# Four segments of 512, 128, 64 and 80 columns in place of three of 448, 224 and 112 in a graph network's second aggregation

## The chip, the cores and the metric

The kernel runs on one core of a Trainium2 chip. The metric is the time of one execution on the device in microseconds (us); a kernel's figure is the median of its runs. The engines are TensorE (PE in the profile; PEld is its loading of weights), VectorE (DVE), ScalarE (ACT), GpSimd (POOL) and SyncE (SP). Each has its own queue of instructions and works through it in order; they wait for each other by semaphores, and for DMAs in the same way.

## The reference, cut to what matters

There are 6250 nodes with 256 features and 100,000 edges. Two blocks follow one another, each a graph layer and a feed-forward layer with a residual connection and a layer norm. The edges arrive sorted by `dst`, not by `src`.

```python
# first graph layer: sums of neighbours' rows by dst
msgs = edge_w[:, None] * x[edge_src]
x_neigh = jax.ops.segment_sum(msgs, edge_dst, num_segments=N)
out = x @ w_self.T + x_neigh @ w_neigh.T           # then divided by its norm
# feed-forward: a shared network and 4 experts, the best 2 of each node
# second graph layer: sums of edge features by src
sums = jax.ops.segment_sum(edge_attr, src, num_segments=n)
counts = jax.ops.segment_sum(jnp.ones((edge_attr.shape[0],), edge_attr.dtype), src, num_segments=n)
edge_attr_agg = sums / jnp.maximum(counts, 1.0)[:, None]
h = jax.nn.relu(jnp.concatenate([x, edge_attr_agg, u[batch]], axis=1) @ W1 + b1)
# feed-forward: 8 experts, the best 2 of each node
```

## The kernel before, in words

The edges are padded to 784 columns of 128. Four columns of edges, 512 in all, are a *run*. Nodes stand in 49 tiles of 128 rows. A sum by node is made of *items*: an item is one run against one tile. VectorE compares the 512 keys of the run with the 128 rows of the tile (a one-hot of 128x512), TensorE multiplies the four 128x128 parts of it with the rows of the run into PSUM, and VectorE adds the result to the tile's sum. A run of sorted edges touches few tiles, so a sorted list of R runs needs at most R + 48 items; the kernel always works through that many.

*First aggregation, by `dst`.* GpSimd gathers rows of normalised node features from DRAM with indirect DMAs, one a column (line 343, 784 of them), into a ring of `SLOTS` = 7 runs. Before it fills a slot again it waits until the products that read it are done (lines 339 and 340). ScalarE weighs the rows of a run (408), VectorE makes the one-hots (563), TensorE the products (673), and VectorE adds them (575). Beside it, ScalarE counts the edges of each node tile by `src` in every segment (`source_count`, 394 to 399, 50 times). After 96 items (`FIRST`) the loop stops: VectorE and TensorE turn these counts into start positions and item tables, one segment after the other (592 to 603 and `item_tables`, 487; TensorE's part is 679 to 685). Then the loop goes on and ranks, in 13 rounds of 8 items, four of 52 buckets a round: a mask, a scan in each segment and a predicated copy (`ranks`, 607 to 618). The outcome is `pos`, the place of every edge in an order by `src` within its segment.

*Scatter.* Behind its last gather, in the same queue, GpSimd writes the edges' features to DRAM in that order, with an indirect DMA for each of the 784 columns (356, then 920), at most four of them on the way. SyncE loads the features in bursts of 28 columns (299, 875). A segment is a range of columns that is sorted by itself; when all its columns have landed, it can be read.

*Dense block.* While the scatter goes on, TensorE, VectorE and ScalarE do the products of the first graph layer and its experts.

*Second aggregation, by `src`.* After the dense block, ScalarE loads runs of a segment from the sorted edges (1041), up to 16 ahead; VectorE and TensorE make items of them as above (one-hot 1373, products 1205, addition 1382). Only ScalarE waits for the scatter, once a segment (1048 to 1050). Its loops go by rounds of 16 items (`STEP4`), and a loop begins at the round in which the segment's first item lies:

```python
ITEMS4 = tuple((c1 - c0) // RUN + NT - 1 for c0, c1 in SEGMENTS)
ITS4_FROM = tuple(sum(ITEMS4[:n]) // STEP4 for n in range(len(SEGMENTS)))
# ScalarE, L1048
for n in range(len(SEGMENTS)):
    for turn in range(TURNS):
        act.wait_ge(s_sca[turn], LANDED[n][turn])
    with act.Fori(ITS4_FROM[n], (ITS4_FROM + (ITS4,))[n + 1]) as it:
        loads(it)
```

Then come the second graph layer and its eight experts, which need the finished sums; a barrier of all engines stands ahead of them.

Of the kernel before, what the change touches and what calls it, by code (L numbers as in the profile page):

```python
# [15 lines left out]
NC = -(-E // (P * RUN)) * RUN  # L16
# [23 lines left out]
NI_A = 248  # L40
assert NI_A % 8 == 0 and FIRST % 8 == 0 and UNTIL % 8 == 0
assert RUNS + NT - 1 <= NI_A <= NI4
SEGMENTS = ((0, 448), (448, 672), (672, NC))
ITEMS4 = tuple((c1 - c0) // RUN + NT - 1 for c0, c1 in SEGMENTS)
NL = sum(ITEMS4)
ITS4 = NL // STEP4
ITS4_FROM = tuple(sum(ITEMS4[:n]) // STEP4 for n in range(len(SEGMENTS)))
assert ITS4 * STEP4 + HALF4 == NL and max(ITEMS4) <= IJ * P
# [74 lines left out]
def build(nc, a, out):  # L123
    ctx = ExitStack()
    def sb(name, shape, dt=f32, scope=None):
        if scope is not None:
            return scope.take(shape, dt)
        return ctx.enter_context(nc.sbuf_tensor(name, shape, dt))
# [4 lines left out]
    with ctx:  # L133
# [79 lines left out]
        if True:  # L213
# [23 lines left out]
            item_f = sb("item_f", [P, IJ], f32, ph)  # L237
            cum = sb("cum", [P, 1 + len(SEGMENTS), NB + 1], f32, ph)
            cnt = sb("cnt", [P, len(SEGMENTS), NB], f32, ph)
            starts = sb("starts", [P, NB + 1], f32, ph)  # L240
# [14 lines left out]
            sev_q = sb("sev_q", [P, IJ], i32, ph)  # L255
            base = sb("base", [P, len(SEGMENTS), NRANK], f32, ph)
            bnum = sb("bnum", [P, NRANK], f32, ph)
# [22 lines left out]
            with nc.Block() as block:  # L280
# [79 lines left out]
                def _(act):  # L360
# [32 lines left out]
                    def source_count(b):  # L393
                        act.wait_ge(s_const, 1)
                        act.wait_ge(s_cnt2, b + 1)
                        for n, (c0, c1) in enumerate(SEGMENTS):
                            last = nc.scalar.activation(junk2[:, c0:c1], src_f[:, c0:c1], ACT.Sign, scale=-1.0, bias=thr_h[:, ds(b, 1)],
# [1744 lines left out]
```

## Time and profile before

| | |
|---|---|
| median of 3 runs | 3171.64 us (3166.49 to 3179.81) |
| the profiled execution | 3179.43 us, span 3177.7 us |
| PE, DVE, ACT, POOL busy | 78%, 45%, 30%, 58% of the span |
| second aggregation's one-hots (L1373) | first at 1755.6, last at 2220.5 us |
| VectorE's waits for its loads | 150.5 us, 3 times, the longest 82.5 us |

The profile is of one execution. Times in its views count from the span's start. "L343" is line 343 of the kernel. A group shows how often an instruction ran, its mean duration and the idle time ahead of it, with what ended that. In a timeline, the bracket at a row's end is the engine's idle time before it and what released it; "issue" means nothing that the profile shows. In a table of stretches, "(x111)" counts the instructions, and the numbers behind are the granted clock of TensorE (1.00 is 2.4 GHz, 0.50 is 1.2 GHz), the busy share of the DMA engines, and GB/s.

### The profile page before, as it was taken

Reading aid. Unit: us, or ns where it says so; the run is one execution under the profiler, and the core shown is the slowest. Engines: PE = TensorE matmul, PEld = TensorE weight load, DVE = VectorE, ACT = ScalarE, POOL = GpSimd, SP = SyncE. Lnnn points to the kernel's source line nnn. Section 1 sums busy time; section 2 is a strip of 40 time slices with the busy share of each in tenths; the row PEclk is TensorE's granted clock in tenths of the full one; section 3 lists DMA queues with packets and bytes.
Section 4 is the critical chain, followed back from the end, with each engine's and each line's share of the span. In section 5 each row is a group of like instructions: output and inputs, shape, how many; then the busy total and the mean of one; then the engine's idle time right before and its main releaser. Section 6 shows DMA issues by size and latency. Waiting matters only on the chain. (4 is left out here: it accounts for less than half of the span.)

```text
span 3177.7 us, 48200 instructions
## 1 busy us (share of the span) xinstructions
PE 2488.2 (78%) x11785; PEld 1961.3 (62%) x11786; DVE 1430.2 (45%) x3684; ACT 951.0 (30%) x2290; POOL 1837.5 (58%) x1901
## 2 busy tenths in 40 slices
PE   0555665666667589999998890919998999999998
PEld 0334444544445456666665890919567888888898
DVE  6322223878873233343343890819585222222222
ACT  4766333333333233443433000000452111111122
POOL 4777777777777677777777767772155222322222
PEclk9878777788888789999999995969899999999999
DMA  6333334333333321212222761725476444444464
GB/s 216 98 104 104 104 104 125 104 104 105 104 103 104 92 66 63 72 63 73 73 72 82 198 175 51 211 86 134 158 245 196 115 108 117 116 118 104 115 181 136
DMA packets 218733, 373.32 MB, mean 117 GB/s; under 512 B 49205, under 2 KB 147358, under 8 KB 217631
## 3 DMA queue, kind: packets, MB, share of 16 engines
q0 software_dynamic: 82928, 157.51, 19.2%
q1 hardware_dynamic: 77916, 154.55, 14.8%
q10 hardware_dynamic: 57812, 60.35, 6.8%
q8 instruction: 33, 0.54, 0.1%
q14 instruction: 44, 0.36, 0.0%
HBM read 290.56 MB, written 81.71 MB: 117 GB/s over the span
## 5 line engine op out<-in xcount | busy, mean ns | idle before, releaser
L920 POOL DMA_INDIRECT sorted_edges<-arena x768 | 744.3, 969 | 303.2 <-issue 225.0
L343 POOL DMA_INDIRECT arena<-xn_rows,arena x784 | 749.6, 956 | 249.2 <-issue 228.1
L673 PE MATMUL psum<-arena 128*128 x1984 | 614.6, 475 | 343.8 <-ACT arena L408 323.2
L673 PEld LDWEIGHTS psum<-arena 128*128 128x128 f32 x1984 | 461.1, 240 | 497.3 <-issue 415.3
L408 ACT ACTIVATE arena<-arena 128x256 f32<-128x256 f32 x784 | 333.9, 496 | 567.5 <-DMA arena<-xn_rows,arena 567.5
L1205 PE MATMUL psum<-arena,acc 128*65 128x128 f32 x2720 | 316.5, 278 | 161.3 <-DVE arena L1373 161.2
L1205 PEld LDWEIGHTS psum<-arena,acc 128*65 128x65 f32 x2720 | 301.4, 140 | 176.2 <-DVE arena L1373 166.1
L1373 DVE SCALAR_TENSOR_TENSOR arena<-psum,acc 128x512 f32<-128x512 f32 x340 | 252.7, 744 | 168.2 <-DMA acc<-sorted_edges 150.5
L1804 PE MATMUL psum<-arena,xr 128*128 x1344 | 299.1, 381 | 2.0 <-DVE xr L2034 2.0
L1791 PE MATMUL psum<-xr 128*128 128x256 f32 x1344 | 299.4, 381 | 0.9 <-DVE xr L2028 0.9
L575 DVE TENSOR_TENSOR acc<-acc,psum 128x256 f32 x248 | 103.2, 416 | 405.8 <-PE psum L673 405.5
L1791 PEld LDWEIGHTS psum<-xr 128*128 128x128 f32 x1344 | 257.0, 191 | 36.7 <-DVE xr L2028 1.3
L1804 PEld LDWEIGHTS psum<-arena,xr 128*128 128x128 f32 x1344 | 253.2, 191 | 35.4 <-issue 2.4
L1573 POOL DMA_INDIRECT out_y_dram<-xr,acc x84 | 130.9, 1558 | 217.9 <-ACT xr L1682 204.8
L563 DVE SCALAR_TENSOR_TENSOR arena<-psum,arena 128x512 f32<-128x512 f32 x252 | 187.8, 746 | 49.6 <-issue 40.7
L2034 DVE TENSOR_SCALAR xr<-psum,arena 128x256 f32<-128x256 f32 x168 | 73.4, 479 | 230.9 <-PE psum L1791 229.1
L1633 ACT ACTIVATE arena<-ident,rcount 128x128 f32<-128x128 f32 x49 | 15.0, 387 | 494.3 <-PEq L844 484.3
L1120 PE MATMUL psum<-arena 128*128 128x512 f32 (+1 forms) x336 | 158.1, 636 | 0.0
L1558 POOL DMA_INDIRECT dispatched<-acc,arena x98 | 94.7, 966 | 105.4 <-DVE arena L1928 60.3
L1682 ACT ACTIVATE xr<-xr,acc 128x256 f32<-128x256 f32 x84 | 42.6, 508 | 348.5 <-DVE xr L2040 348.5
L2040 DVE TENSOR_TENSOR xr<-psum,acc 128x256 f32<-128x256 f32 x84 | 35.7, 424 | 218.9 <-PE psum L1804 218.9
L1568 POOL COPY acc<-acc 128x18 f32<-128x18 f32 x43 | 8.7, 203 | 216.9 <-DVE xr L2028 210.8
(320 smaller groups left out, 3203.9 us busy)
## 6 DMA issues: line engine op xcount, KB each, us to landing
xr<-in_f_W_dram SPq DMA_DIRECT2D x63, 1024.0 KB, 5.1
acc<-sorted_edges ACTq DMA_DIRECT2D x340, 132.0 KB
arena<-in_attr_dram SPq DMA_DIRECT2D x28, 924.0 KB, 5.2
arena<-xn_rows,arena POOLq DMA_INDIRECT x784, 2.8
sorted_edges<-arena POOLq DMA_INDIRECT x784
arena<-hidden_parts SPq DMA_DIRECT2D x7, 1792.0 KB, 8.4
arena<-dispatched SPq DMA_DIRECT2D x42, 265.0 KB, 2.8
arena<-in_f_W_dram SPq DMA_DIRECT2D x8, 1024.0 KB, 12.0
```

Source lines behind the costliest of these rows:

```text
L343: pool.indirect_dma_start(out=rows[:, c, :], out_offset=None, in_=xn_d, in_offset=bass.IndirectOffsetOnAxis(ap=idx[:, c:c + 1], axis=0)).t ...
L408: last = nc.scalar.activation(row, row, ACT.Copy, scale=w_c[:, ds((it * SLOTS + u) * RUN + c, 1)])
L563: nc.vector.scalar_tensor_tensor(hot[:, u, :, :], iota_p.unsqueeze(1).to_broadcast([P, RUN, P]), tile_b0[:, ds(i, 1)], dst_c[:, ds((run - ...
L575: nc.vector.tensor_tensor(there, there, psum[:, bank(u), 0:D], ALU.add).then_inc(s_acc, 1)
L673: last = nc.tensor.matmul(psum[:, bank(u), 0:D], hot[:, u, c, :], rows[:, ds(slots[k] + c, 1), :].squeeze(1), start=c == 0, stop=c == RUN - 1)
L920: pool.indirect_dma_start(out=edges_d, out_offset=bass.IndirectOffsetOnAxis(ap=pos_i[:, c:c + 1], axis=0), in_=stage[:, q % 2, c % SC, :], ...
L1120: last = nc.tensor.matmul(psum[:, b + m % 3, 0:w], w1[:, j, m, :], yT[:, j, columns(c)], start=j == 0, stop=j == 1)
L1205: last = nc.tensor.matmul(psum[0:EA + 1, bank4(u), 0:P], rows4[:, u, c, 0:EA + 1], hot4[:, u % RING, c, :], start=c == 0, stop=c == RUN - 1)
L1373: nc.vector.scalar_tensor_tensor(hot4[:, u % RING, :, :], iota4.unsqueeze(1).to_broadcast([P, RUN, P]), tile_b[:, ds(it * STEP4 + u, 1)], ...
L1573: pool.indirect_dma_start(out=out["y"], out_offset=bass.IndirectOffsetOnAxis(ap=wide_meta[:, u, h, 0:1].bitcast(i32), axis=0), in_=wide_y[ ...
L1791: last = nc.tensor.matmul(psum[:, 1 + m // 2, m % 2 * W:(m % 2 + 1) * W], wide_w[:, u, c, m * P:(m + 1) * P], wide_xT[:, c, :], start=c == ...
L1804: last = nc.tensor.matmul(psum[:, 5 + h, 0:D], wide_hT[:, m, h * P:(h + 1) * P], fw2[:, ds(e, 1), m, :].squeeze(1), start=m == 0, stop=m = ...
```

## The change

One line: the bounds of the segments.

```diff
-SEGMENTS = ((0, 448), (448, 672), (672, NC))
+SEGMENTS = ((0, 512), (512, 640), (640, 704), (704, NC))
```

`NC` is 784. The items of the segments were 160, 104 and 76, in all 340; they are 176, 80, 64 and 68, in all 388. Everything that loops over the segments now runs four times.

VectorE, at the stop after item 96: the third table is smaller, and behind its copy into the list (L602) a fourth begins.

```order
-L602 CAST arena<-psum 1x2x76
+L602 CAST arena<-psum 1x2x64
+L593 COPY arena<-psum 128x51
+L595 TENSOR_TENSOR arena<-psum,arena 128x50
+L597 TENSOR_SCALAR arena<-arena 128x50
+L489 CAST arena<-arena 128x51
+L490 TENSOR_SCALAR arena<-arena 128x51
+L491 TENSOR_TENSOR arena<-arena 128x50
```

The fourth table has the same 21 instructions as the others, most of which wait for the one before; TensorE does its turn into a row (L652) once more.

VectorE, in the ranking loop behind the tables: the scans of one bucket (L613), between the mask and the predicated copy.

```order
 L613 ISA
-L613 SCALAR_TENSOR_TENSOR arena<-psum,arena 128x448
+L613 SCALAR_TENSOR_TENSOR arena<-psum,arena 128x512
 L613 ISA
-L613 SCALAR_TENSOR_TENSOR arena<-psum,arena 128x224
+L613 SCALAR_TENSOR_TENSOR arena<-psum,arena 128x128
 L613 ISA
-L613 SCALAR_TENSOR_TENSOR arena<-psum,arena 128x112
+L613 SCALAR_TENSOR_TENSOR arena<-psum,arena 128x64
+L613 ISA
+L613 SCALAR_TENSOR_TENSOR arena<-psum,arena 128x80
```

The same 784 columns are scanned in four instructions for three.

ScalarE, at the start of the second aggregation: the list of items is longer, and there is one loop of loads more.

```order
-L1032 DMA acc<-item_rows 128x340
-L1033 DMA acc<-item_rows 2x340
+L1032 DMA acc<-item_rows 128x388
+L1033 DMA acc<-item_rows 2x388
+L1051 UNCONDITIONAL_BRANCH
+L1051 ISA
+L1036 TENSOR_LOAD acc
+L1040 REGISTER_ALU
+L1041 ISA
+L1041 DMA acc<-sorted_edges 128x264
```

The loops now cover rounds 0 to 11, 11 to 16, 16 to 20 and 20 to 24 of 16 items each, in place of 0 to 10, 10 to 16 and 16 to 21; four items stand behind the last round in both. GpSimd's instructions are the same as before.

## Rows read from the trace of the kernel before

**Rows 1.** The page: GpSimd's busy tenths in 40 slices; the group of gathers.
```profile
POOL 4777777777777677777777767772155222322222
...
L343 POOL DMA_INDIRECT arena<-xn_rows,arena x784 | 749.6, 956 | 249.2 <-issue 228.1
```

**Rows 2.** Stretches of the second aggregation, one-hots (L1373): start:end, length, busy (count), clock, DMA.
```profile
1750.00:1909.00 159.00, 118.82 (x160) 0.97 0.68 186
...
1989.00:2082.00 93.00, 71.39 (x96) 0.96 0.77 218
...
2142.00:2228.00 86.00, 62.47 (x84) 0.94 0.50 132
```

**Rows 3.** Timeline, last scatter to last addition: start, length, engine, line, operation.
```profile
2137.18 0.97 POOL L920 DMA_INDIRECT sorted_edges<-arena  x1 [0.30 <-issue]
...
2143.05 0.75 DVE L1373 SCALAR_TENSOR_TENSOR arena<-psum,acc 128x512 f32<-128x512 f32 x1 [63.73 <-DMA acc<-sorted_edges]
...
2223.12 0.28 DVE L1382 TENSOR_TENSOR acc<-acc,psum 65x128 f32 x1 [0.21 <-DVE acc L1382]
```

**Rows 4.** Stretches of the tail: PE, PEld, DVE, ACT, POOL busy (count), clock, DMA.
```profile
2143.00:2149.00 6.00, 5.15 (x24) 5.15 (x25) 5.45 (x13) 0.00 (x0) 6.00 (x2) 0.50 0.79 206
2160.00:2200.00 40.00, 39.83 (x358) 38.62 (x357) 37.72 (x87) 0.00 (x0) 2.78 (x1) 1.00 0.59 153
```

**Rows 5.** Timeline of the tables: last addition, second and third segment's copy, first products.
```profile
517.92 0.42 DVE L575 TENSOR_TENSOR acc<-acc,psum 128x256 f32 x1 [3.96 <-PE psum L673]
...
527.76 0.21 DVE L593 COPY arena<-psum 128x51 f32<-128x51 f32 x1
...
534.49 0.21 DVE L593 COPY arena<-psum 128x51 f32<-128x51 f32 x1
...
542.92 16.98 PE L673 MATMUL psum<-arena 128*128 x64 [2.17 <-issue]
```

**Rows 6.** Timeline behind the tables: a run weighed, and the next gather.
```profile
547.98 1.70 ACT L408 ACTIVATE arena<-arena 128x256 f32<-128x256 f32 x4 [7.13 <-DMA arena<-xn_rows,arena]
549.27 0.95 POOL L343 DMA_INDIRECT arena<-xn_rows,arena  x1 [2.05 <-issue]
```

**Rows 7.** Timeline at the first products of the kernel.
```profile
104.59 16.00 PE L673 MATMUL psum<-arena 128*128 x64 [5.73 <-DVE arena L563]
...
109.17 0.96 POOL L343 DMA_INDIRECT arena<-xn_rows,arena  x1 [4.40 <-PE psum L673]
```

**Rows 8.** Stretches, scatters of line 920 alone: POOL busy (count), clock, DMA.
```profile
1756.00:1908.00 152.00, 107.22 (x111) 0.98 0.69 189
1909.00:1985.00 76.00, 55.15 (x58) 0.51 0.16 50
1990.00:2080.00 90.00, 59.86 (x63) 0.97 0.78 221
2082.00:2137.00 55.00, 41.78 (x44) 0.53 0.08 26
```

**Rows 9.** VectorE's scans by form, to 1150 us; one bucket's three in the timeline.
```profile
L613 DVE TENSOR_TENSOR_SCAN arena<-psum,arena 128x224 f32<-128x224 f32 x52 | 34.2, 657 | 0.0
...
L613 DVE TENSOR_TENSOR_SCAN arena<-psum,arena 128x112 f32<-128x112 f32 x52 | 22.0, 424 | 0.0
...
554.66 2.07 DVE L613 TENSOR_TENSOR_SCAN arena<-psum,arena 128x448 f32<-128x448 f32 x3
```

**Rows 10.** Stretches of the first aggregation, columns as in rows 4.
```profile
375.00:400.00 25.00, 16.16 (x48) 11.74 (x49) 5.53 (x10) 8.62 (x21) 19.03 (x20) 0.80 0.36 105
575.00:600.00 25.00, 18.46 (x61) 15.05 (x62) 22.80 (x34) 8.62 (x21) 18.91 (x21) 0.73 0.35 104
```

**Rows 11.** Waits, 700 to 800 us: total, times, longest.
```profile
DVE acc L575 <- PE psum L673: 11.4, 5, 3.5
```

**Rows 12.** Timeline of ScalarE: a segment's count, and the next weighing.
```profile
204.31 0.37 ACT L397 ACTIVATE arena<-arena 128x112 f32<-128x112 f32 x1
...
206.73 1.70 ACT L408 ACTIVATE arena<-arena 128x256 f32<-128x256 f32 x4 [1.96 <-DMA arena<-xn_rows,arena]
```

## The prediction

> **What bounds the kernel now.** I read the page's strip of slices first, then the gathers and scatters of GpSimd (POOL), then the three stretches of the second aggregation, and last the table stage of the first one, because the change adds work there.
>
> GpSimd works without a hole until the end of the scatter: 784 gathers of the first aggregation, each taking (749.6 + 249.2) / 784 = 1.274 us with the idle time before it, and then 784 scatters of edge columns into `sorted_edges` [rows 1]. That queue is the clock of the first 2140 us. The second aggregation reads what is scattered, so it starts each segment when that segment's last column has landed. It ran 160, 96 and 84 one-hot items in three stretches [rows 2]. The last 84 are what matters: the last scatter was issued at 2137.18, the first one-hot behind it began at 2143.05, after 63.73 us of idle time, and the last addition began at 2223.12 [rows 3]. Nothing before 2137 in the second aggregation is on the path, as VectorE and TensorE wait for the scatter anyway. Two quantities set the end: when the scatter ends, and how many items are left then.
>
> **The tail, a gain.** By columns, the last segment had 112 / 4 + 48 = 76 items and now has 80 / 4 + 48 = 68. But the load loops of ScalarE run over whole rounds of 16 items: before, segments 1 and 2 meet at item 264, which is no multiple of 16, so the last loop begins at item 256 and 84 items stand behind the last wait, as the trace shows [rows 2]. Now the boundaries are 176, 256 and 320, all multiples of 16, and 388 - 320 = 68 stand behind it: 16 fewer. The mean over the tail is (2223.12 + 0.28 - 2143.05) / 84 = 0.96 us an item [rows 3], but that includes a start at a granted clock of 0.50, the lower of the two levels (1.2 GHz), after the engine had idled; the missing items come out of the part at full clock, where 358 matmuls, eight an item, took 40 us: 0.894 us an item [rows 4]. 16 x 0.894 = **14.3 us less**.
>
> **One more segment, off the path.** There are 48 more items in all (388 for 340), and one more wait and restart. Before, 256 items ran under the scatter; now 176 + 80 + 64 = 320 do. The 640 to 704 segment is the late one: the last 80 columns take 100 to 114 us at 1.25 to 1.43 us a column [rows 8], so column 704 lands near 2030, and 64 items at 0.94 to 0.96 us (90 us for 96 items, and the tail's mean) [rows 2, 3] end near 2095, over 40 us before the scatter does. If that cover were gone, its items would add to the tail at 0.894 us each.
>
> **The scatter under more loads, a loss.** While items ran, 111 columns were scattered in 152 us, 1.369 us a column; in the pause behind them 58 in 76 us, 1.310 us [rows 8]. The 64 further items keep the loads going for some 64 x 0.94 = 60 us more, about 44 columns: 44 x 0.059 = **2.6 us more**. The bounds: nothing, if the two stretches differ by chance, and 44 x (1.429 - 1.250) = 7.9 us by the other pair of stretches, of which the busy one also holds weight loads that stay where they are [rows 8]. I take 2.6, since its pair differs in the items alone.
>
> **A fourth table in the first aggregation, a loss.** Between items 95 and 96 VectorE makes the item tables, one segment after the other, with a trip to TensorE in each, and the products stand still. From one segment's first copy to the next it is 534.49 - 527.76 = 6.73 us; the whole stop, from 517.92 to the first matmul at 542.92, is 25.0 us, 8.3 a segment [rows 5]. The fourth adds between 6.7 and 8.3; I take 7.3, nearer to the repeated part. Whether this reaches GpSimd is decided by the ring of 7 runs of gathered rows. The gather after the stop began at 549.27, 2.05 us after the one before it instead of 0.30, so 1.75 us late [rows 6]; ScalarE's row there shows why: rows that a burst of attribute loads had delayed landed at 547.98. So the ring was just not the last thing missing. The same situation at the kernel's start gives the ring's own price: products began at 104.59, and the gather that needs the first of them freed began at 109.17, 4.58 us later [rows 7]. At 542.92 + 4.58 = 547.5 the ring came free just when the gather was due (549.27 - 1.75 = 547.52). With the stop 7.3 us longer it comes free at 554.8: 554.8 - 549.27 = 5.5 us after where the gather now stands. Every later gather and scatter is queued behind it on GpSimd, which has no holes to give that back: **5.5 us more**, between 0 (the ring has a slot more than I think) and 8.3.
>
> **The small additions, at nothing.** Each of 52 ranks gets a fourth scan over the same 784 columns. Three scans took 2.07 us together where the 112-column one alone takes 0.424 [rows 9], so a fourth costs between nothing and 0.424 us, likeliest near 0.15: 2.07 less 784 columns at (0.657 - 0.424) / 112 us, shared by three. It is hidden as VectorE still waited for products 11.4 us in a stretch of 100 [rows 11], that is some 14 ranks, so 2 us are wanted there. ScalarE counts 50 buckets with one more operation, 0.37 us and a read-out; it idled 1.96 us for the gather in that round [rows 12]. Both could cost only what exceeds this idle time.
>
> **The sum.** -14.3 + 2.6 + 5.5 = -6.2 us. The profiled execution took 3179.43 us (its span of 3177.7 and 1.7 around it), 7.8 above the median of 3171.64; it would become 3173.2, and the median **3165.4 us**, 0.2% less. A measurement of this kernel can tell about 0.5% (16 us) from no change, so this is "same".
>
> **Rivals.**
> The ring covers the longer stop. For it: GpSimd's delay now was from a landing, not the ring. Against: the start of the kernel shows the ring holding the gather 4.40 us [rows 7]. Then -14.3 + 2.6 = -11.7, 3159.9 us; with an undisturbed scatter as well, -14.3, 3157.3.
>
> The scatter suffers as in the other pair of stretches: -14.3 + 7.9 + 5.5 = -0.9, 3170.7 us. For it: the DMA share is 0.78 against 0.08 there. Against: the weight loads in that stretch.
>
> Slower: the added scans hold up the gathers. Each would cost its whole length on GpSimd's path: 52 x 0.424 = 22.0 us [rows 9], -6.2 + 22.0 = +15.8, 3187.4 us. Place: the ranking loop behind the tables; it decides from the point where VectorE's round of 8 items with four ranks is longer than GpSimd's round. VectorE is busy 22.80 of 25 us there, which speaks for it. Against: GpSimd's 25 us hold 21 gathers with 18.91 us busy there and 20 with 19.03 before the ranks, when VectorE was busy 5.53 [rows 10].
> The Trainium skill, "SBUF — State Buffer", section "SBUF: two separate sides", has a rule by which this could happen without VectorE being full: an instruction of VectorE in a two-port mode locks GpSimd out of the port through which it writes the descriptors of its DMAs. By it each added scan could stop a gather for its whole length, the same +15.8; without it the sum stays at -6.2. The trace does not bear it out for the scans that are there: the gathers' pace is the same with and without them [rows 10].
>
> **Chances and range.** My forecast 0.58, the ring covers 0.17, the scatter suffers 0.16, slower by the scans 0.09. The runs shown lie from 3166 to 3180, so a median can be off by some 5 us. The range runs from below the first rival's lower end, 3153, to 3178, which holds the first three cases and leaves the fourth out. Faster by over 0.5% (below 3155.8) needs the first rival's lower end and luck: 0.10. Slower by over 0.5% (above 3187.5) is about half of the fourth case and a little: 0.06. Same: 0.84.
>
> **What would show it.** In the profile after: 68 one-hots behind the last wait, at 0.9 us; a stop of some 32 us before item 96, and a gather gap of about 7 us at 547 to 555; the first scatter 5 to 6 us later than before; the last one 8 us later, near 2145; the end of the second aggregation near 2217. The forecast is wrong if the gather gap is absent, if the last scatter comes later than 2152, or if GpSimd waits for products again in the ranking loop.

## The result, and the profile after

The changed kernel takes **3159.0 us** (median of 7 runs, 3157.7 to 3165.3), the kernel before, beside it on the same chip, 3174.0 us (7 runs, 3166.5 to 3179.8). The ratio is 0.996 with a 95% interval of 0.9947 to 0.9973: 12.7 us less by the ratio, 15.0 by the two medians. By the prediction's bound of 0.5% that is "same", though the interval reaches just across the bound. The forecast was 6.2 us less. In time order the two profiled executions (3158.95 us against 3179.43) differ like this:

| stretch | before, us | after, us | difference |
|---|---|---|---|
| start to the first gather | 69.25 | 68.30 | -0.95 |
| to the gather behind the tables | 480.02 | 486.62 | +6.60 |
| to the last gather | 512.96 | 511.86 | -1.10 |
| to the last scatter | 1074.95 | 1071.35 | -3.60 |
| to the first one-hot behind it | 5.87 | 5.54 | -0.33 |
| to the first load of the second block's experts (L1479) | 85.39 | 70.33 | -15.06 |
| to the end of the span | 949.26 | 943.20 | -6.06 |
| span | 3177.7 | 3157.2 | -20.5 |

Two rows came out near their forecasts (+6.6 for +5.5, and -15.1 for -14.3). The row up to the last scatter was forecast at +2.6, for the additional loads, and is -3.6; the last row, -6.1, was not forecast at all. These two make the result look larger than the forecast; the experiments have to say whether they belong to the change.

The page's strip and group of gathers, against [rows 1]:

```profile
POOL 4777776777777677766777767763165222322222
...
L343 POOL DMA_INDIRECT arena<-xn_rows,arena x784 | 747.3, 953 | 257.0 <-issue 224.6
```

GpSimd is still the clock up to the scatter's end; its idle time before gathers grew from 249.2 to 257.0 us. The timeline shows where: at the stop for the tables (start, length, engine, line, operation; against [rows 5, 6]).

```profile
518.15 0.42 DVE L575 TENSOR_TENSOR acc<-acc,psum 128x256 f32 x1 [5.41 <-PE psum L673]
...
535.20 0.21 DVE L593 COPY arena<-psum 128x51 f32<-128x51 f32 x1
...
541.89 0.21 DVE L593 COPY arena<-psum 128x51 f32<-128x51 f32 x1
...
550.36 14.97 PE L673 MATMUL psum<-arena 128*128 x56 [2.13 <-ACT arena L408]
...
554.92 0.95 POOL L343 DMA_INDIRECT arena<-xn_rows,arena  x1 [9.06 <-PE psum L673]
```

A fourth copy stands 6.69 us behind the third, the products come back at 550.36 after a stop of 32.2 us, and the next gather waits 9.06 us, by this profile for products, where the row in [rows 6] names nothing. 554.92 is near what the ring's price gave (554.8).

The stretches of the second aggregation by its one-hots, against [rows 2]:

```profile
1765.00:1936.00 171.00, 130.62 (x176) 0.96 0.66 186
1936.00:2030.00 94.00, 59.51 (x80) 0.93 0.59 170
2030.00:2100.00 70.00, 47.60 (x64) 0.91 0.68 209
...
2142.00:2213.00 71.00, 50.58 (x68) 0.93 0.48 130
```

There are four stretches of 176, 80, 64 and 68, as the boundaries at whole rounds say, and the third is over before 2100, under the scatter. The end of the scatter and the tail, against [rows 3, 4]:

```profile
2138.13 0.96 POOL L920 DMA_INDIRECT sorted_edges<-arena  x1 [0.30 <-issue]
...
2143.67 0.75 DVE L1373 SCALAR_TENSOR_TENSOR arena<-psum,acc 128x512 f32<-128x512 f32 x1 [49.81 <-DMA acc<-sorted_edges]
...
2208.64 0.28 DVE L1382 TENSOR_TENSOR acc<-acc,psum 65x128 f32 x1 [0.21 <-DVE acc L1382]
```

```profile
2160.00:2200.00 40.00, 39.82 (x358) 38.52 (x356) 37.80 (x87) 0.00 (x0) 3.71 (x2) 1.00 0.53 142
```

The tail is 64.97 us from its first one-hot to its last addition, 80.07 before, and its pace is the same: 358 matmuls in 40 us. But the last scatter stands only 0.95 us later than before, where 8 us were forecast, and so the last addition comes at 2208.64, where 2217 was forecast.

The small additions: one bucket's four scans, a stretch of the ranking loop, and a wait, against [rows 9, 10, 11].

```profile
561.80 2.17 DVE L613 TENSOR_TENSOR_SCAN arena<-psum,arena 128x512 f32<-128x512 f32 x4
```

```profile
575.00:600.00 25.00, 15.97 (x61) 12.94 (x60) 22.66 (x38) 8.73 (x22) 19.04 (x20) 0.84 0.36 105
```

```profile
DVE acc L575 <- PE psum L673: 9.2, 5, 2.7
```

The fourth scan adds 0.10 us (2.17 for 2.07), GpSimd does 20 gathers in these 25 us, 19.04 of them busy, beside 38 instructions of VectorE, and VectorE still has 9.2 us of waiting in the same 100 us, 2.2 less than before.

### The profile page after: what moved, and what is told of

Same layout as the page of the kernel before. It is cut to its first block and busy times, and to the rows that moved or that the text cites. A ratio compares the mean times of both kernels' runs of the same rounds, so it can differ in the third digit from the quotient of the medians.

```text
span 3157.2 us, 49946 instructions
## 1 busy us (share of the span) xinstructions
PE 2520.6 (80%) x12181; PEld 1996.2 (63%) x12182; DVE 1483.2 (47%) x3855; ACT 964.5 (31%) x2390; POOL 1832.5 (58%) x1901
## 5 line engine op out<-in xcount | busy, mean ns | idle before, releaser
L343 POOL DMA_INDIRECT arena<-xn_rows,arena x784 | 747.3, 953 | 257.0 <-issue 224.6
L673 PE MATMUL psum<-arena 128*128 x1984 | 603.0, 467 | 352.6 <-ACT arena L408 324.8
L673 PEld LDWEIGHTS psum<-arena 128*128 128x128 f32 x1984 | 450.3, 234 | 505.2 <-issue 428.2
L1205 PE MATMUL psum<-arena,acc 128*65 128x128 f32 x3104 | 361.9, 279 | 97.9 <-DVE arena L1373 97.6
L1205 PEld LDWEIGHTS psum<-arena,acc 128*65 128x65 f32 x3104 | 346.7, 141 | 113.0 <-DVE arena L1373 101.9
L1373 DVE SCALAR_TENSOR_TENSOR arena<-psum,acc 128x512 f32<-128x512 f32 x388 | 288.3, 744 | 106.4 <-DMA acc<-sorted_edges 74.4
L1791 PEld LDWEIGHTS psum<-xr 128*128 128x128 f32 x1344 | 257.0, 191 | 36.7 <-DVE xr L2028 1.3
```

The costliest lines, as they stand in the source:

```text
L343: pool.indirect_dma_start(out=rows[:, c, :], out_offset=None, in_=xn_d, in_offset=bass.IndirectOffsetOnAxis(ap=idx[:, c:c + 1], axis=0)).t ...
L673: last = nc.tensor.matmul(psum[:, bank(u), 0:D], hot[:, u, c, :], rows[:, ds(slots[k] + c, 1), :].squeeze(1), start=c == 0, stop=c == RUN - 1)
L1205: last = nc.tensor.matmul(psum[0:EA + 1, bank4(u), 0:P], rows4[:, u, c, 0:EA + 1], hot4[:, u % RING, c, :], start=c == 0, stop=c == RUN - 1)
L1373: nc.vector.scalar_tensor_tensor(hot4[:, u % RING, :, :], iota4.unsqueeze(1).to_broadcast([P, RUN, P]), tile_b[:, ds(it * STEP4 + u, 1)], ...
L1791: last = nc.tensor.matmul(psum[:, 1 + m // 2, m % 2 * W:(m % 2 + 1) * W], wide_w[:, u, c, m * P:(m + 1) * P], wide_xT[:, c, :], start=c == ...
```

## The experiments

They ran in three groups, each with its own runs of the kernel before on the same chip. "Faster by" is worked out from the ratio, on 3174 us.

**The tail without a fourth table**, three times:

```diff
-SEGMENTS = ((0, 448), (448, 672), (672, NC))
+SEGMENTS = ((0, 512), (512, 704), (704, NC))
```

> The kernel before with segments of 512, 192 and 80 columns: three tables as before, 176 + 96 + 68 = 340 items, boundaries at 176 and 272, whole rounds of 16, so 68 items behind the last wait as in the changed kernel, without its fourth table. Theory A (GpSimd's queue carries every delay to the end of the scatter): no gap of 9 us in the gathers, so the last scatter about 5.5 us earlier than in the changed kernel; 14.3 us faster than before and 5.5 us faster than the changed kernel. Theory B (the scatter takes the table's delay back, so that the fourth table is free): as fast as the changed kernel within 2 us. If the changed kernel's gain were not from the tail at all: as slow as the kernel before.

Measured: 3160.7 us against 3176.0, ratio 0.9947 (0.9925 to 0.9968), 16.8 us faster. In its profile the tail is that of the changed kernel and the gather gap that of the kernel before:

```profile
549.17 0.95 POOL L343 DMA_INDIRECT arena<-xn_rows,arena  x1 [2.35 <-PE psum L673]
```

```profile
2142.00:2213.00 71.00, 50.57 (x68) 0.93 0.48 130
```

So the shorter tail needs no fourth segment, and without the table it brings about its whole 14.3 us. That the last scatter comes 5.5 us earlier than in the changed kernel is not seen in this pair of profiles (2137.42 against 2138.13), and theory B isn't decided by it: the changed kernel on the same chip was 9.2 us faster than before (below), and the two intervals overlap. The two repeats:

> The second run of three segments of 512, 192 and 80 columns: boundaries at whole rounds of 16 items, 68 items behind the last wait, and three tables in the stop. Theory A (the tail gains 14 to 15 us, the fourth table costs what its gap in the gathers shows): 14 to 16 us faster than the kernel before, and 3 to 6 us faster than the changed kernel on the same chip. Rival B (the scatter takes the table's delay back): as fast as the changed kernel, within 1 us.

> Three segments of 512, 192 and 80 columns for the third time. Theory A (the tail alone counts, no fourth table): 14 to 17 us faster than the kernel before, ratio 0.9947 to 0.9956. Rival B (no better than the changed kernel, whose three comparisons gave 5 to 13 us): 9 us faster, ratio 0.9972.

Measured: 3157.4 against 3172.0, ratio 0.9952 (0.9935 to 0.997), and 3161.0 against 3174.5, ratio 0.9961 (0.9944 to 0.9978). The mean of the three ratios is 0.9953, 14.8 us faster. Rival B of the last two is out in the first of them (the changed kernel beside it gave 0.9987, and the intervals don't overlap) and not decided in the second, whose 0.9961 lies between the two forecasts. Their last scatters came at 2126.57 and 2131.91, those of the changed kernel's three profiles at 2138.13 to 2139.05.

**Half of the tail's gain in the kernel before**: its last two load loops meet at item 264 and no longer at 256, by a half round.

```diff
+                    def half_round(half):
+                        runs = runs_of(ITS4_FROM[2] * STEP4 + half * RING, RING)
+                        for k in range(RING):
+                            load(ITS4_FROM[2], half * RING + k, runs[k])
...
+                        if n == 2:
+                            half_round(1)
-                        with act.Fori(ITS4_FROM[n], (ITS4_FROM + (ITS4,))[n + 1]) as it:
+                        with act.Fori(ITS4_FROM[n] + (n == 2), (ITS4_FROM + (ITS4,))[n + 1]) as it:
                             loads(it)
+                        if n == 1:
+                            half_round(0)
```

> The kernel before with its segments of 448, 224 and 112 columns, and one edit: the load loop of the second segment ends and that of the third begins in the middle of round 16, at item 264, where the segments meet, and not at item 256. 76 items stand behind the last wait for 84. If items behind the last wait are what is paid: 8 x 0.894 = 7.2 us faster than before (0.23%). If the gain of the changed kernel came from elsewhere (the restart's clock, the next block, a luckier scatter): no change within 2 us.

Measured: 3168.5 us against 3176.0, ratio 0.9972 (0.9957 to 0.9986), 8.9 us faster, so "no change within 2 us" is out. The one-hots behind the last wait:

```profile
2142.00:2220.00 78.00, 56.52 (x76) 0.94 0.48 131
```

76 for 84, with the segments as they were: half of the changed kernel's 16 items is a matter of where a loop of rounds begins, not of the columns.

**Few items behind the last wait, without cover for the segment ahead:**

```diff
-SEGMENTS = ((0, 448), (448, 672), (672, NC))
+SEGMENTS = ((0, 512), (512, 768), (768, NC))
```

> Three segments of 512, 256 and 16 columns: 176, 112 and 52 items, all boundaries at whole rounds. Only 52 items stand behind the last wait (84 in the kernel before), but the 112 of the second segment cannot start before column 768 has landed, some 16 columns at 1.25 us, 20 us before the end of the scatter. Theory A (what counts are the items still to do when the scatter ends, not the length of the last segment): the second aggregation ends near 2137 - 20 + 6 + (112 + 52) x 0.9 = 2271 us instead of 2223, 45 to 50 us slower than the kernel before. Rival B (only the items behind the last wait count): 32 items fewer at 0.89 us, 28 us faster.

Measured: 3220.3 us against 3174.5, ratio 1.016 (1.0125 to 1.0195), 50.8 us slower. The stretches by one-hots, and the tail's two ends in the timeline:

```profile
1945.00:2100.00 155.00, 0.00 (x0) 0.50 0.20 65
2100.00:2111.00 11.00, 2.97 (x4) 0.50 0.43 123
2111.00:2122.00 11.00, 8.92 (x12) 0.94 0.79 223
2122.00:2262.00 140.00, 110.05 (x148) 1.00 0.46 136
```

```profile
2107.43 0.75 DVE L1373 SCALAR_TENSOR_TENSOR arena<-psum,acc 128x512 f32<-128x512 f32 x1 [181.62 <-DMA acc<-sorted_edges]
...
2260.89 0.28 DVE L1382 TENSOR_TENSOR acc<-acc,psum 65x128 f32 x1 [0.21 <-DVE acc L1382]
```

After 2122, when the last scatter is issued, 148 items are left, though only 52 belong to the last segment. Theory A holds and rival B is out: what counts is what is still to do when the scatter ends. Its 2271 us came out as 2260.89, since the scatter in this profile ended 15 us ahead of [rows 3].

**A longer stop at the tables**, in the kernel before: the last segment's table is computed 4, and in a second kernel 16, additional times. The results are not used.

```diff
+                    for extra in range(4):
+                        item_tables(P * RUN, SEGMENTS[-1][0] // RUN, SEGMENTS[-1][1] // RUN)
```

> The kernel before with the last segment's item table computed four times more on VectorE at the stop after item 96 (outcomes unchanged), a stop longer by 4 x 4.6 = 18.4 us. Theory A: the ring of gathered rows comes free at 547.5 + 18.4 = 565.9, so a gather gap of about 19 us, 16.6 us more than now; everything behind it on GpSimd moves by that, and the time rises by 16.6 us (0.52%). Theory B (the scatter or the block behind it gives it back): the gap is there, but the last scatter moves by less than 5 us, and the time by less than 5 us. If the ring covers the stop: no gap, no change.

Measured: 3188.1 us against 3176.0, ratio 1.0035 (1.0023 to 1.0048), 11.1 us slower.

```profile
565.04 0.95 POOL L343 DMA_INDIRECT arena<-xn_rows,arena  x1 [16.77 <-PE psum L675]
...
2145.20 0.97 POOL L922 DMA_INDIRECT sorted_edges<-arena  x1 [0.30 <-issue]
```

The gap is there, so the ring does not cover the stop, and theory B (less than 5 us in the scatter and in the time) is out. Theory A's 16.6 us lies above the interval (7.3 to 15.2 us): it rests on 4.6 us a table, and in the profile one extra table takes 3.6 us (544.26 to 547.86 from one's L489 to the next), so the four take 14.4 us. The last scatter came at 2145.20, 8 us later than in [rows 3]. After the changed kernel's 0.95 us this looked as if the scatter took back 5 us or a quarter of any delay, and 16 tables were to tell these apart.

> The kernel before, with 16 more computations of the last segment's table in the stop of VectorE, whose results are not used. Each took 3.6 us in the run with four of them, so the stop is 57.6 us longer, and the gather behind it should begin near 547.5 + 57.6 = 605 us, with a gap of about 58 us. Theory A (what the stop adds is passed on whole to the end): 56 to 58 us slower than the kernel before. Rival B (the scatter takes back a constant 5 us of any delay, as the runs with 7 and 15 us of gap seem to show): about 51 us slower, with the time from the scatter's column 16 to its last near 1042 us for 1047 before. Rival C (a quarter of the delay is taken back): about 43 us slower, that time near 1033 us.

Measured: 3228.9 us against 3172.0, ratio 1.0184 (1.016 to 1.0208), **58.4 us slower** for a stop that is 16 x 3.6 = 57.6 us longer. Theory A's 56 to 58 us lie in the interval (50.8 to 66.0 us), rival C is out, and rival B's 51 us stand at its edge.

```profile
604.80 0.95 POOL L343 DMA_INDIRECT arena<-xn_rows,arena  x1 [59.65 <-PE psum L675]
...
2187.10 0.97 POOL L922 DMA_INDIRECT sorted_edges<-arena  x1 [0.31 <-issue]
...
2271.89 0.28 DVE L1384 TENSOR_TENSOR acc<-acc,psum 65x128 f32 x1 [0.21 <-DVE acc L1384]
```

**The kernel before, against itself:**

> The kernel before, unchanged, timed against itself as any other kernel. It says what such a comparison makes of no change at all: a ratio of 1 within 0.15% if the intervals shown so far are honest. Its profile gives a second measurement of the scatter from column 16 to the last. Theory A (the 1042 us of the profiles with a longer stop, against 1046 to 1048 without, are chance, as 1038 us of the second run of three whole-round segments says): anything from 1038 to 1048 us. Rival B (a later scatter runs faster by about 5 us): 1046 to 1048 us.

Measured: ratio 1.001 (0.9991 to 1.0029), within the 0.15% that was expected. Its profile:

```profile
547.19 0.95 POOL L343 DMA_INDIRECT arena<-xn_rows,arena  x1 [1.18 <-PE psum L673]
...
2129.66 0.97 POOL L920 DMA_INDIRECT sorted_edges<-arena  x1 [0.30 <-issue]
...
2135.53 0.75 DVE L1373 SCALAR_TENSOR_TENSOR arena<-psum,acc 128x512 f32<-128x512 f32 x1 [64.74 <-DMA acc<-sorted_edges]
...
2214.84 0.28 DVE L1382 TENSOR_TENSOR acc<-acc,psum 65x128 f32 x1 [0.21 <-DVE acc L1382]
```

The same kernel issues its last scatter 7.5 us earlier than in [rows 3]. From column 16 of the scatter to the last it took 1040.9 us here and 1046.0 there; three whole-round segments gave 1047.0, 1038.2 and 1041.9, the longest stop 1041.4. So a scatter of 1041 us needs no longer stop ahead of it: the -3.6 us of the table above lies within what two profiles of one kernel differ by, theory A holds, and rival B of the longest stop has lost its ground. This profile also shows the ring at its limit: here the gather behind the tables waits for products, with three tables, and so it does in four more of the seven profiles with three (1.75 to 2.35 us).

**The changed kernel, two more times:**

> The changed kernel once more, beside the others on one chip, for its spread and a second profile. The gather gap of 9 us, the first scatter 4.5 us behind that of the kernel before and 68 items behind the last wait repeat exactly, as instructions set them. Theory A: the last scatter falls 5 to 8 us behind that of the kernel before in this second profile; its 1.0 us in the first was luck, and so were the 6 us won in the first 40 us of the block behind. Theory B: the last scatter again within 2 us of it.

> The changed kernel again, to stand beside the three whole-round segments on the same chip. Theory A: 9 to 11 us faster than the kernel before, with the block behind the second aggregation as long as before (947 to 952 us). Rival B (the 6 us by which that block was shorter in the first run of it belong to the change): 15 us faster, that block near 943 us.

Measured: 3168.2 us against 3176.0, ratio 0.9971 (0.996 to 0.9983), 9.2 us faster; and 3166.2 against 3172.0, ratio 0.9987 (0.9974 to 1.0), 4.1 us faster. With the first 12.7 the mean is **8.7 us**. The block behind the second aggregation took 943.2, 949.1 and 942.7 us in the three profiles. In the first of these two runs the last scatter goes by theory B: it came at 2139.05, 1.87 us behind [rows 3] (and 9.4 behind the second profile of the kernel before); the block is long, as theory A has it. The gap and the first scatter did not repeat exactly (8.14 us for 9.06, and 5.2 us behind the kernel before for 4.5). Both theories of the last run miss: its gain is below the 9 to 11 us of theory A, and its block is short as rival B has it, but with the smallest gain of the three. So the block's length in one profile says nothing of the size of the gain.

**The changed kernel without loads beside the scatter**: every segment waits for the last column.

```diff
-                            act.wait_ge(s_sca[turn], LANDED[n][turn])
+                            act.wait_ge(s_sca[turn], LANDED[-1][turn])
```

> The changed kernel, but the loads of every segment wait for the last column of the scatter, so no item runs beside the scatter. Of interest is the scatter alone, from its column 520 to its last (of 784). With the items beside it this took 361.4 us in the changed kernel and 359.8 in the one before. Theory A (the items' loads cost the scatter 0.059 us for each column that is scattered beside them; about 218 columns are, in the changed kernel): 361.4 - 218 x 0.059 = 348.5 us. Rival B (the loads cost nothing, the two stretches of the profile differed by chance): about 361 us. Rival C (the other pair of stretches, 0.179 us a column): 361.4 - 218 x 0.179 = 322 us. The kernel as a whole gets slower by 320 items at 0.89 us less what the scatter gains: some 270 to 285 us.

Measured: 3451.1 us, once, 279.1 us above the median before (270 to 285 were expected). The scatter from column 520 to the end, in this kernel (the scatters of line 920: busy, count, clock, DMA):

```profile
1772.40:2126.00 353.60, 254.21 (x264) 0.50 0.18 56
```

353.4 us, against 361.4, 361.1 and 361.3 in the changed kernel's three profiles: 320 items cost the scatter 7.9 us, 0.036 us for each of 218 columns, in place of 0.059. Rival C (0.179 us) is out. Theory A's price is 1.6 times what was found, and this is one profile; the three whole-round segments ranged from 355.4 to 361.0 with their loads. From column 16 to the last, this kernel (1030.9 us) and that with the late segment (1033.3 us), the two with the fewest loads beside the scatter, have the shortest scatters of all 13 profiles; the others lie from 1038.2 to 1048.2. That the loads cost something is likely; how much is not settled.

## Why the prediction was right

The forecast, "same" at -6.2 us, holds: the time lay in its range. The number alone shows little. In the first result's profiles the scatter, by chance, and the second block's clock added to the gain, and 3159.0 us stands nearer to the first rival's 3159.9 than to the forecast's 3165.4; the changed kernel's three gains (12.7, 9.2 and 4.1 us) lie on both sides of either. What decides are the terms; they stand against more profiles as follows. The tail is measured from the first one-hot behind the last wait to the last addition.

| term | forecast, us | measured, us |
|---|---|---|
| tail, 68 items for 84 | -14.3 | -14.8: a mean of 64.62 in six profiles with 68, of 79.43 in four with 84 |
| fourth table | +5.5 | +6.5: first gather to the gather behind the tables, a mean of 486.24 in four profiles with four tables, of 479.7 in seven with three |
| scatter under more loads | +2.6 | +1.6 as an estimate: 44 columns at the 0.036 of a single profile; below what profiles of one kernel differ by |
| scans, counts | 0 | 0: from the gather behind the tables to the last one 511.7 to 511.9 us with four scans a bucket, 511.7 to 513.0 with three |
| sum | -6.2 | -6.7; timed -12.7, -9.2, -4.1, mean -8.7 |

*The tail.* Right, in count and in price: the missing items come out of the part at full clock. Half a round alone gave 8.9 for 7.2, three whole-round segments 14.8 for 14.3.

*The fourth table.* Right in place, and 1 us too small in size. The stop grew from 25.0 to 32.2 us, by 7.2 where 7.3 were taken; against [rows 6] the gather comes 5.65 us later, over all profiles 6.5. The prediction took 1.75 us off, as it put the gather's delay in [rows 6] down to a landing; five of the seven profiles with three tables show it waiting for products already. That it reaches the end is shown by the longest stop, 58.4 us for 57.6. The first rival (the ring covers it) is out by the 9.06 us gap. In the timed runs the table, with 48 more items beside the scatter, is what lies between the changed kernel and three whole-round segments: 14.8 - 8.7 = 6.1 us over all runs, 7.6 and 11.1 us on the two chips that timed both.

*What failed* is a statement of what would show it: "the last one 8 us later, near 2145", and with it the end near 2217. The last scatter was at 2138.13, 0.95 us later. Of the terms behind the 8 us the table's is shown. The loads' 2.6 us can't be seen in the scatter itself: from the last gather to the last scatter it took 1071.0 to 1071.6 us in the changed kernel's three profiles, 1069.8 to 1077.1 in the three with the segments and the stop of the kernel before. The statement asked one pair of profiles for what they can't tell: the same kernel's last scatter came at 2137.18 and 2129.66. The +0.95 looked like a further term (the scatter takes delay back), and the longest stop with the second profile of the kernel before removed it. The second rival (the scatter suffers at 0.179 us a column) is out by the kernel without loads beside the scatter.

*The third segment.* It lay under the scatter as forecast. With a segment of 256 columns ahead of 16, the cover was gone and the kernel 50.8 us slower.

*The scans.* The slower rival did not come. The Trainium skill, "SBUF — State Buffer", section "SBUF: two separate sides", has the rule that a two-port instruction of VectorE keeps GpSimd from writing its descriptors; with one scan more a bucket the trace shows no such stop: 20 gathers in 25 us with 19.04 busy, as [rows 10] had without any scan. GpSimd doesn't wait for products in the ranking loop either: no idle time before a gather there is over 0.3 us.

*The rest of the first result*, 6.1 us in a block that the change doesn't touch, is a matter of TensorE's clock at the block's start. Stretches of the kernel before, then of the kernel after, from that block's first load on (PE, PEld, DVE, ACT, POOL busy, granted clock, DMA):

```profile
2228.40:2240.40 12.00, 10.45 (x35) 7.45 (x36) 2.27 (x8) 3.90 (x13) 0.64 (x6) 0.58 0.28 89
2240.40:2252.40 12.00, 12.00 (x19) 4.57 (x19) 5.82 (x10) 5.90 (x11) 0.00 (x0) 0.57 0.15 37
2252.40:2264.40 12.00, 12.00 (x55) 10.17 (x55) 5.05 (x18) 2.01 (x7) 0.00 (x0) 1.00 0.53 205
```

```profile
2214.00:2226.00 12.00, 10.49 (x35) 7.44 (x36) 2.27 (x8) 3.89 (x13) 0.64 (x6) 0.55 0.32 89
2226.00:2238.00 12.00, 12.00 (x42) 7.22 (x42) 7.47 (x15) 7.74 (x17) 0.00 (x0) 1.00 0.43 157
```

Both begin near the lower level (0.50 of full speed, 1.2 GHz). In the first 12 us they do the same 35 matmuls. Then the kernel after has the full clock and does 42 in 12 us; the kernel before is mostly at the lower level (0.57) and does 19. A second profile of the changed kernel has the long form too:

```profile
2226.30:2238.30 12.00, 12.00 (x19) 4.60 (x18) 5.95 (x10) 6.01 (x11) 0.00 (x0) 0.57 0.16 42
```

In five of the nine long profiles, here the first run of three whole-round segments, the clock stays at 0.50 and 17 are done:

```profile
2225.20:2237.20 12.00, 12.00 (x17) 4.85 (x16) 5.00 (x8) 5.34 (x10) 0.00 (x0) 0.50 0.00 0
```

So it comes and goes within one kernel. The Trainium skill, "TensorE: Matmul & The Clock Gate", section "What's actually happening", says that the number of matmuls done at the low clock at a kernel's start varies from run to run, and that this ramp costs under 1% of a typical kernel's span. Here it is the start of a block, and the trace agrees: 6 us of 3160 are 0.2%, which is as much as the change itself was forecast to give.

Open is whether a tail of 68 items makes the short form likelier: 4 of 6 profiles with 68 have it, and none of 7 with another count. If all 13 were alike, the four would fall on those six once in some 48 times. The timed means don't ask for it, as the terms alone give them (-6.7 for -8.7, and -14.8 for -14.8), but they are not exact enough to rule it out.

## What to carry to other kernels

Where a consumer chases a producer in segments, count the items that are left when the producer ends, by the loop's own granularity: half of this gain stood in a boundary that fell inside a round of 16, and three segments at whole rounds (512, 192 and 80 columns) beat the change by 6 to 11 us, since each segment also costs a table at a place where all wait. A cost on a queue without holes is passed on, even from 1600 us ahead of where that queue is waited for. Before a difference of some us between two profiles is explained, profile the old kernel again: here it moved its own last scatter by 7.5 us.

## What had not been expected of the hardware

The clock's return at the second block's start came in a short and a long form, within one kernel too, which differ by 7.6 us in the block's mean length (942.5 to 943.2 us in four profiles, 948.7 to 952.5 in nine). And GpSimd's 768 scatters of line 920, with nothing changed in them, took 743.9 and 744.3 us of busy time in the two profiles of the kernel before, but the waits for their landings 73.6 and 77.7 us: most of what the scatter varied by.
